# Graph attention's running-maximum shrink factor from TensorE and ScalarE, and its walks written out instead of looped

**Profiler page.** One profiled execution on the slowest core, in us unless ns is written; L12 is line 12 of the kernel. 1 busy time (PEld: TensorE's weight loads), 2 busy tenths in 40 slices (PEclk: granted clock), 3 DMA queues, 4 the chain that ended last, 5 costly groups with the idle time before them and its releaser, 6 DMA issues. The chain is left out here.

```text
span 3887.8 us, 72004 instructions
## 1 busy us (share of the span) xinstructions
PE 3064.0 (79%) x15504; PEld 2002.7 (52%) x15505; DVE 2879.3 (74%) x7298; ACT 1877.0 (48%) x4622; POOL 1761.1 (45%) x1766
## 2 busy tenths in 40 slices
PE   3788888668888873778788887688888787769797
PEld 2444444334444452655555555465555555459644
DVE  5677777767777737279899888739898898842366
ACT  2577777567777732254444443244444444223201
POOL 3677777477777700165555552025555455100000
PEclk8899999889999996899999999689999999889899
DMA  5576766256666600276666663046666666110272
GB/s 135 166 220 218 220 215 213 85 183 214 216 219 218 220 33 30 94 208 181 176 187 185 180 186 108 19 153 183 181 189 179 177 189 176 55 32 18 97 291 98
DMA packets 295653, 616.74 MB, mean 159 GB/s; under 512 B 122977, under 2 KB 175894, under 8 KB 295446
## 3 DMA queue, kind: packets, MB, share of 16 engines
q0 software_dynamic: 119808, 385.20, 34.5%
q1 hardware_dynamic: 172128, 226.38, 17.0%
q10 hardware_dynamic: 3510, 3.20, 0.2%
HBM read 471.75 MB, written 142.88 MB: 158 GB/s over the span
## 5 line engine op out<-in xcount | busy, mean ns | idle before, releaser
L1518 POOL DMA_INDIRECT rows<-dram_kv,src_idx x832 | 786.4, 945 | 839.9 <-PE bank L1598 459.8
L679 POOL DMA_INDIRECT rows<-dram_x_parts,src_idx x832 | 891.4, 1071 | 301.4 <-issue 252.9
L702 PE MATMUL bank<-src_onehot_a,dst_onehot_a 128*128 128x512 fp8e4 (+1 forms) x3640 | 806.8, 357 | 48.6 <-DVE acc L816 48.5
L1598 PE MATMUL bank<-rows,edge_node 128*128 128x264 f32 x1664 | 583.3, 435 | 87.8 <-DVE acc L1830 83.3
L1555 PE MATMUL bank<-queries,node_edge 128*128 x1664 | 535.8, 406 | 43.7 <-DVE s L1720 33.2
L702 PEld LDWEIGHTS bank<-src_onehot_a,dst_onehot_a 128*128 128x128 bf16 x3640 | 322.6, 98 | 316.6 <-issue 79.8
L816 DVE TENSOR_TENSOR acc<-bank,acc 128x257 f32 (+1 forms) x832 | 350.6, 421 | 172.1 <-PE bank L721 109.6
L1720 DVE TENSOR_TENSOR s<-bank,rows 128x512 f32<-128x512 f32 x416 | 284.7, 684 | 120.1 <-issue 73.5
L1598 PEld LDWEIGHTS bank<-rows,edge_node 128*128 128x128 f32 x1664 | 277.6, 197 | 176.6 <-DVE acc L1830 121.9
L797 DVE TENSOR_SCALAR src_onehot_a<-node_halves,slot_half,slot_one 128x1600 uint16<-128x1600 uint16 x520 | 365.9, 705 | 0.0
L1830 DVE TENSOR_TENSOR acc<-bank,acc 128x264 f32 x832 | 349.8, 420 | 4.9 <-PE bank L1598 4.4
(11 more groups left out here) (292 smaller groups left out, 4876.3 us busy)
## 6 DMA issues: line engine op xcount, KB each, us to landing
dram_edge_counts<-row_counts SPq DMA_DIRECT2D x104, 800.0 KB
rows<-dram_edge_counts SPq DMA_DIRECT2D x25, 800.0 KB
rows<-dram_counts_turned SPq DMA_DIRECT2D x25, 800.0 KB
counts_in<-dram_edge_counts SPq DMA_DIRECT2D x78, 192.0 KB
dram_counts_turned<-counts_out SPq DMA_DIRECT2D x78, 192.0 KB, 2.4
rows<-dram_x_parts,src_idx POOLq DMA_INDIRECT x832
rows<-dram_kv,src_idx POOLq DMA_INDIRECT x832, 4.1
dram_kv<-kv_out SPq DMA_DIRECT2D x50, 260.0 KB, 2.0
```

Source lines behind the costliest of these rows:

```text
L679: pool.indirect_dma_start(t.rows[:, slot, j, 0:3 * width // 2], None, table, bass.IndirectOffsetOnAxis(t.src_i[:, k:k + 1], 0)).then_inc(g ...
L702: mm = pe.matmul(counts(c), dst_onehot[:, ring, n, :], src_onehot[:, ring, n, :].bitcast(F8)[:, edges(c)], start=c in ON_DVE and n == 0, s ...
L1518: pool.indirect_dma_start(t.rows[:, slot, j, :], None, d.kv, bass.IndirectOffsetOnAxis(t.src_i[:, k:k + 1], 0)).then_inc(gathered[slot], 16)
L1598: pe.matmul(t.ps[3 + j % 2][:, 0:W], onehot[:, slot, j, :], t.rows[:, slot, j, 0:W], start=True, stop=True).then_inc(part_done, 1)
```

**Old kernel.**

- time, median of 3 runs: 3891.01 us (3885.94 to 3891.78)
- profiled execution: 3889.97 us
- its span: 3887.8 us
- TensorE busy: 3064.0 us (79%)
- VectorE busy: 2879.3 us (74%)
- ScalarE busy: 1877.0 us (48%)
- GpSimd busy: 1761.1 us (45%)
- VectorE, product of queries and rows (L1720), 416 times: 284.7 us busy, 120.1 us idle before it, 73.5 us of that put down to "issue"

**Computes.**

```
q = (h @ Wq).reshape(n, H, DK); k = (h @ Wk)...; v = (h @ Wv)...
e = jnp.sum(q[dst] * k[src], axis=-1) / np.sqrt(DK)
m = jax.ops.segment_max(e, dst, num_segments=n)
a = jnp.exp(e - m[dst])
z = jax.ops.segment_sum(a, dst, num_segments=n)
msg = v[src] * (a / (z[dst] + 1e-09))[:, :, None]
agg = jax.ops.segment_sum(msg, dst, num_segments=n).reshape(n, H * DV)
out = _layer_norm(agg @ Wo + h, g, b)
```

**Change tried.** The three VectorE steps of the shrink factor go. TensorE, in the same step that turns the new maxima, forms old minus new in one PSUM bank by two small accumulating matmuls (the second with a negated identity). ScalarE then takes Relu of the negated, scaled difference, the exponential of its negative, and subtracts one. The walks of TensorE, ScalarE, VectorE and SyncE in `attend` are written out for all 52 batches and the lag.

```diff
+def each_batch(eng, step, lag=0):
+    for i in range(NBATCH + lag):
+        step(i, i % SLOTS)
@@ block.sync, block.tensor, block.scalar, block.vector of attend
-            over_batches(sp, step, lag=1)
+            each_batch(sp, step, lag=1)
-            over_batches(pe, step, lag=3)
+            each_batch(pe, step, lag=3)
-            over_batches(act, step, lag=3)
+            each_batch(act, step, lag=3)
-            over_batches(dve, step, lag=3)
+            each_batch(dve, step, lag=3)
@@ turn_max (tensor)
                 if in_loop(b) or b >= 2:
                     pe.wait_ge(rescaled, b - 1)
+                    pe.wait_ge(fall_ready, b - 1)
...
-                    mm = pe.transpose(old_max, chain_max[:, 1 - par, 2 * G - 1:2 * G], t.ident[0:H, 0:H])
+                    pe.matmul(drop, chain_max[:, 1 - par, 2 * G - 1:2 * G], t.ident[0:H, 0:H], start=True, stop=False,
+                              skip_group_check=True)
+                    mm = pe.matmul(drop, seg_max[0:H, 0:1], minus_ident[:, :], start=False, stop=True,
+                                   skip_group_check=True)
@@ find_weights (scalar)
-                    act.wait_ge(drop_ready, b)
+                    act.activation(fall[:, :], drop, ACT.Relu, scale=-SCALE).then_inc(fall_ready, 1)
+                    act.wait_ge(fall_ready, b)
+                    act.activation(shrink[:, :], fall[:, :], ACT.Exp, scale=-1.0).then_inc(shrink_ready, 1)
+                    act.wait_ge(shrink_ready, b)
                     if in_loop(b) or b >= 2:
-                        act.wait_ge(shrink_used, b - 1)
-                    act.activation(shrink[:, :], drop[:, :], ACT.Exp, scale=SCALE).then_inc(shrink_ready, 1)
+                        act.wait_ge(spread_done, b - 1)
+                    act.activation(shrink_less_1[:, :], shrink[:, :], ACT.Identity, bias=t.minus_one[0:1, :]).then_inc(shrink_used, 1)
@@ compare, find_drop, less_1 (vector)
-                if in_loop(b) or b >= 1:
-                    if in_loop(b) or b >= 2:
-                        dve.wait_ge(drop_ready, b - 1)
-                    dve.tensor_copy(first_max[:, :], max_cols[0:1, 0:H]).then_inc(first_kept, 1)
-
-            def find_drop(b):
-                dve.wait_ge(first_kept, b)
-                if in_loop(b) or b >= 2:
-                    dve.wait_ge(shrink_ready, b - 1)
-                dve.tensor_tensor(drop[:, :], old_max, first_max[:, :], ALU.subtract).then_inc(drop_ready, 1)
-
-            def less_1(b):
-
-                dve.wait_ge(shrink_ready, b)
-                if in_loop(b) or b >= 2:
-                    dve.wait_ge(spread_done, b - 1)
-                dve.tensor_scalar(shrink_less_1[:, :], shrink[:, :], 1.0, -1.0, ALU.min, ALU.add).then_inc(shrink_used, 1)
```

More of the change, by code:

```diff
@@ L450, in _ @@
             dve.memset(t.eps[:, :], LN_EPS)
+            dve.memset(t.minus_one[:, :], -1.0)
             dve.memset(t.acc[:, :], 0.0)
@@ L1384, in attend @@
         unused_2 = t.work[0:GH, 0, 2 * P:3 * P]
-        first_max = sb("first_max", [1, H])
-        drop = sb("drop", [1, H])
+        minus_ident = sb("minus_ident", [H, H])
+        fall = sb("fall", [1, H])
         shrink = sb("shrink", [1, H])
@@ L1423, in attend @@
         weight_ready = sem("weight_ready")
-        first_kept = sem("first_kept")
-        drop_ready = sem("drop_ready")
+        fall_ready = sem("fall_ready")
         shrink_ready = sem("shrink_ready")
@@ L1446, in attend @@
         max_cols = t.ps[7][:, 0:G * H]
-        old_max = t.ps[7][0:1, G * H:G * H + H]
+        drop = t.ps[7][0:1, G * H:G * H + H]
         spread = t.ps[7][:, 256:256 + H]
@@ L1708, in _ @@
             dve.tensor_reduce(own_head[:, :], blocks.rearrange("p j h -> p h j"), AX_X, ALU.add)
+            dve.tensor_scalar(minus_ident[:, :], t.ident[0:H, 0:H], -1.0, None, ALU.mult)
             dve.tensor_copy(head_own[:, :, :], t.ident[0:H, 0:H].unsqueeze(1).to_broadcast([H, G, H])
@@ L1846, in step @@
                         score(batch_of(i, j, SCORE), *place(slot, j, SCORE))
-                    if j == 6 and has_batch(i - 2) and (in_loop(i) or i >= 3):
-                        less_1(i - 2)
                     if has_pair(s - SUM):
@@ L1858, in step @@
                         compare(i - 2, slot % 2)
-                        if in_loop(i) or i >= 3:
-                            find_drop(i - 2)
-            over_batches(dve, step, lag=3)
+            each_batch(dve, step, lag=3)
 def after_attention(nc, t, d, layer):
@@ L2307, in program @@
         t.eps = sb("eps", [P, 1])
+        t.minus_one = sb("minus_one", [P, 1])
         t.dst_at = sb("dst_at", [P, K])
```

**Effect.** Run time went down by 4.3%.

The changed kernel takes 3723.74 us (median of 4 runs, 3718.48 to 3726.84) against 3890.09 us before: 166.3 us less, ratio 0.9572 (95% interval 0.9556 to 0.9589).

What follows compares the result with a forecast made beforehand. VectorE sets the pace in attention's walks, busy 13.04 of 13.60 us a batch, with TensorE the next limit. 3891 - 78 (loops) - 36 (shrink factor) = 3777 us, range 3748 to 3815.

Steps and rivals of the forecast that it cites:

- The three VectorE steps: In attention's walks: steps of 0.15, 0.15 and 0.18 us leave VectorE, some 0.45 us a batch, 46 us, 36 taken.
- The jumps back: VectorE in attention's walks: 11 jumps back a walk cost 3.8 us each, 84 us in both walks.
- fetching the longer code: Walks written out: the longer code has to be fetched too, so 78 of the 84 us were taken.
- The loop term: Attention's walks: written out, the streams have no jump, which saves 78 us.
- some waits on TensorE would open: Attention's walks: TensorE is not far behind VectorE, so 36 of the 46 us were taken.
- The factor's arrival at TensorE: Attention's walks: ScalarE delivers the factor about when VectorE did, or a little sooner, before TensorE needs it.
- The way to the other side: Every engine: written-out code fetched late, 3.8 us in each of 104 batches, 395 us more, about 4170 us; slower 0.04.

**Why the direction was right and the size too small.**

**The main cause.** The forecast was 114 us less, 78 for the loops and 36 for the shrink factor; 166 us were measured. 130 of them come from VectorE's loop alone: with only VectorE's walk written out, and everything else as before, the kernel took 3755.22 us against 3884.91. By the time from the first to the last rescaling of the accumulator (once a batch, L1820 before and L1817 after; 50 intervals in each of the two walks, 100 together), the gain splits into three parts. The second row is the kernel before with 226 bare semaphore increments put into VectorE's stream ahead of its first attention walk; they leave the loops as they are and move them along in the stream:

| step | both walks, us | less, us |
|---|---|---|
| before | 1437.6 | |
| loops kept, but moved to where the jump does not stall | 1351.4 | 86.2 |
| all four written out, old shrink factor | 1308.5 | 42.9 |
| changed kernel: written out, new shrink factor | 1275.1 | 33.4 |

**The jumps back.** VectorE jumps back 11 times in each walk. The prediction priced the 22 jumps at 3.8 us, 84 us, read from the interval of a batch against the walk's mean. That holds: 86.2 us, 3.9 a jump. It then allowed 6 us for fetching the longer code; no such cost shows on VectorE, where in the changed kernel "issue" idle before the product of queries and rows is 0.2 us in the first walk and none in the second.

**The step that failed: that a loop costs only its jumps.** The loop term was 78 us and measured 129 by the walks, 130 by the times. Left out were the 42.9 us that the walks lose inside the turns of the loop, 0.43 us an interval on average. In the loop a wait's count is worked out in a register. The trace shows it at the wait for the accumulation's matmul: in the loop 379 register operations of 40 ns, written out 375 semaphore instructions of 21 ns, for nearly as many additions (rows of VectorE's sequencer, DVEq, for most of the first walk, kernel before and then changed; the columns are count, shortest/median/longest ns, first and last start in us):

```profile
L1829 DVEq ALU_OP  x379: 40/40/45, 1701.8 to 2385.2; - x190
```

```profile
L1826 DVEq EVENT_SEMAPHORE  x375: 21/21/21, 1701.1 to 2299.1; - x188
```

Where the 42.9 us lie can be read from the starts on VectorE in the loop without stalls and in the walk written out, both with the old factor. In four places of a batch the next instruction starts later in the loop, and elsewhere the starts hardly differ. One is the rescaling, which starts 0.94 us after the product ahead of it and written out 0.78 us: 15.9 us in the two walks. Its idle rows in the first walk, in the loop and then written out:

```profile
L1823 DVE SCALAR_TENSOR_TENSOR acc<-bank,acc 128x264 f32 x51 | 22.0, 432 | 13.4 <-issue 13.1 <-DVE acc L1833 0.2
```

```profile
L1826 DVE SCALAR_TENSOR_TENSOR acc<-bank,acc 128x264 f32 x51 | 22.0, 432 | 5.9 <-issue 1.9 <-DVE acc L1836 0.2
```

The other three stand behind short instructions of 0.15 to 0.18 us (the layout of the segment ends, the second small scan, the difference of the maxima). Written out, the next one starts 0.09 to 0.12 us after their start, in the loop 0.17 to 0.19 us after it: 21.8 us in the two walks. No row shows idle time for it, since the short instruction still counts as busy. The difference of the maxima and the product behind it, in the loop and then written out:

```profile
1850.30 0.15 DVE L1800 TENSOR_TENSOR drop<-bank,first_max 1x8 f32<-1x8 f32 x1
1850.47 0.69 DVE L1723 TENSOR_TENSOR s<-bank,rows 128x512 f32<-128x512 f32 x1
```

```profile
1847.57 0.15 DVE L1803 TENSOR_TENSOR drop<-bank,first_max 1x8 f32<-1x8 f32 x1
1847.65 0.69 DVE L1726 TENSOR_TENSOR s<-bank,rows 128x512 f32<-128x512 f32 x1
```

That register work is what delays these starts is inferred from the sequencer rows; no run changed it alone. The hint stood in the rows that the prediction quoted: undisturbed batches with 0.33 and 0.17 us of "issue" before the rescaling, on the engine that sets the pace. They were read as part of the batch, and not as part of the loop.

**The three VectorE steps.** The steps that leave VectorE (copy of the maximum, difference, less one) were priced at 0.45 us a batch, 46 us, of which 36 were taken because some waits on TensorE would open. With the walks written out, the new shrink factor is worth 33.4 us of walks, and 36 us as the difference of the two gains in time (166.3 - 130.3): the size of the term was right. Its reason was not quite. From start to start the three steps took 0.45 us in the unstalled loop but 0.34 us written out, so that 0.1 us of the 0.45 belonged to the loop; no wait on TensorE of that size opened. The 0.33 us of the new factor and the 0.43 us of the loop's turns together are about the 0.73 us by which a batch away from any jump got shorter (13.46 to 12.73).

The term is right only for walks written out. With the new factor and all four loops put back, the kernel took 3848.15 us against 3884.91, 36.8 us less, but all of it because the jumps of the second walk no longer stalled. In loops whose jumps do not stall, a walk took 681.4 us with the new factor and 676.5 with the old one; in loops that stall, 720.2 and 717.1. So without the writing-out the new factor gains nothing: VectorE, shorter by three steps, waits 0.6 us a batch for TensorE (29.1 us in 47 batches). TensorE in turn waits 0.47 us for ScalarE's one-hots, which stand behind three small steps that last from 0.16 to 0.30 us, and then stands 0.65 us in "issue". In the changed kernel the first of these is 0.30 us, the second is gone, and VectorE's wait for TensorE is all but gone too, 5.9 us in 832 additions. How much each has to do with it was not taken apart. The sum treated the two halves of the change as independent, and they are not.

**The factor's arrival at TensorE.** It was forecast that ScalarE delivers the factor about when VectorE did, before TensorE needs it. For the changed kernel this is right: TensorE waited 1.7 us in all for it. For the kernel before it was a misreading, as TensorE waited there 47.3 us in 102 batches; off the pacing engine, this changed nothing in the sum.

**The way to the other side.** The rival was that code written out is fetched late again and again, with a stall like that of a jump in each of the 104 batches, 395 us more. It did not come. (Its figure of 4170 us is the forecast plus 395; the gain that it would take back is the 114 us of the sum, not 120.)

**Why the jump stood.** Before, VectorE's next instruction after the first jump started 4.1 us after the branch. With 226 bare semaphore increments ahead of VectorE's first attention walk, the loops unchanged, it started after 0.4 us, and the kernel took 3794.82 us against 3883.3; with 256 increments it started after 4.3 us, and the kernel took 3888.97 us. So the stall hangs on where the body lies in the instruction stream, modulo 256 instructions as far as these two runs tell, and not on the branch as such. The Trainium skill (Runtime: NRT & Kernel Launch, section Instruction fetch mechanics) says that the instruction memory is refilled in blocks of 16 KiB, 256 instructions, that most engines hold two of them and TensorE more, and that a taken branch to a target outside what is held has to fetch it. The runs agree with it in that a shift by 226 took the stall away and one by 256 brought it back. TensorE did not stall, its next instruction started 0.3 us after its branch, which agrees too; but ScalarE did not either (0.2 us), and whether TensorE's larger memory, the length of its body or its place is the reason was not tested. Exactly which places stall was not mapped.

**What to carry to other kernels.**

Price a hardware loop on the pacing engine in two parts: the stall behind each jump back, from the sequencer's branch row to the next row of the same engine, and the register steps in every turn. Of the second part "issue" idle in undisturbed turns is a sign and not the size: here more of it lay behind short instructions that count as busy, and the time from start to start showed it. Judge each loop by itself, since the same body can stall in one place of the stream and not in another; a kernel that gets faster or slower by some 40 us a loop after a change elsewhere in that engine's code may only have moved it (86.2 us for the two loops here). When two halves of a change seem to add up, compare stage by stage before believing it: here the new factor alone took 36.8 us off and the writing-out alone 130.3, which gave the whole, and the 36.8 were a loop that had shifted.

**What was not expected of the hardware.**

- With the new factor in loops, VectorE's next instruction after a jump back came 4.0 us after the branch in one walk and 0.3 us in the next, with the same body and in the same execution; with the old factor and a body twice as long it came after 4.3 us, no more.
- Adding 226 instructions that only count a semaphore up made a kernel 88.5 us faster.
- The stall costs TensorE its clock as well. In the kernel before, the window behind a jump has a granted clock of 0.88, the next batch 1.00:

```profile
1751.00:1765.60 14.60, 11.36 (x50) 8.00 (x51) 13.24 (x37) 5.87 (x16) 4.79 (x6) 0.88 0.37 112
```

TensorE had stood idle for 3.50 us, and its first pair of matmuls after that took 1.25 us where 0.61 to 0.71 are usual, as at the lower of its two levels (1.2 GHz against 2.4). Over whole walks the granted clock was 0.97 with the stalls and 0.99 to 1.00 in the same loops without them. How much of the 86.2 us is due to that was not measured apart.
